# Order of the small work in the first two expert units of an attention and mixture-of-experts kernel

### What does this kernel compute?

```python
scores = softmax(x @ gate_w.T)
topk_w, topk_i = top_k(scores, 4)
topk_w = topk_w / (topk_w.sum(-1) + 1e-20)
buf  = the tokens of each expert, in order, at most CAP = 256      # [16, 256]
wbuf = their weights
xg   = xpad[buf]                                                   # gathered rows, 512 wide
gact = silu(einsum('ech,ehi->eci', xg, w_gate))                    # i = 352
mid  = gact * einsum('ech,ehi->eci', xg, w_up)
eout = einsum('eci,eih->ech', mid, w_down) * wbuf[..., None]
y    = zeros.at[buf].add(eout)
shared = silu(x @ sw_gate) * (x @ sw_up) @ sw_down
return y + shared
```

### What was edited?

In the first unit VectorE makes all low parts of the second expert's weights and rows ahead of the comparison for the third expert; TensorE no longer looks for the third expert's places there, and ScalarE rounds the second expert's rows before the second product. In the second unit TensorE finds the third expert's places behind the first column chunk and, behind the down matmuls of the first expert, finds the fourth expert's places and turns the third expert's rows. ScalarE rounds those rows behind its weighing, and VectorE puts the decoding and the small steps between the low parts of the weights. All other units keep their order.

```diff
--- before.py
+++ after.py
@@ -889,12 +889,18 @@
 
             def unit(e, k, before, next2):
                 expert_gu(e, k, 0)
+                if e == 1:
+                    slots(2)
                 expert_gu(e, k, 1)
-                if next2:
+                if next2 and e > 1:
                     slots(e + 2)
-                rows_t(e + 1, 1 - k)
+                if e != 1:
+                    rows_t(e + 1, 1 - k)
                 if before:
                     expert_down(e - 1, 1 - k)
+                if e == 1:
+                    slots(3)
+                    rows_t(2, 0)
                 expert_gu(e, k, 2)
 
             def last_unit(e, k):
@@ -1162,11 +1168,16 @@
                 e_silu(e, k, 0)
                 e_round(e, k, 0)
                 e_silu(e, k, 1)
+                if not before:
+                    round_rows(1, 1)
                 e_round(e, k, 1)
-                round_rows(e + 1, 1 - k)
+                if e > 1:
+                    round_rows(e + 1, 1 - k)
                 split_d(e, k)
                 if before:
                     weigh(e - 1, 1 - k)
+                if e == 1:
+                    round_rows(2, 0)
                 e_silu(e, k, 2)
 
             def last_unit(e, k):
@@ -1844,6 +1855,37 @@
                                    ALU.subtract)
                 dve.tensor_tensor(ed[k][0:EK[2], 2, 1, :], raw_d[k][0:EK[2], 2, :],
                                    ed[k][0:EK[2], 2, 0, :].bitcast(fp32), ALU.subtract).then_inc(ed_l, 1)
+
+            def first_unit():
+                low_w(1, 1, 0)
+                low_w(1, 1, 1)
+                e_middle(0, 0, 0)
+                low_w(1, 1, 2)
+                low_w(1, 1, 3)
+                e_low(0, 0, 0)
+                e_middle(0, 0, 1)
+                low_rows(1, 1)
+                one_hot(2)
+                e_low(0, 0, 1)
+                low_d(0, 0)
+
+            def second_unit():
+                e_middle(0, 0, 2)
+                low_w(2, 0, 0)
+                e_low(0, 0, 2)
+                decode(2, 0)
+                one_hot(3)
+                low_w(2, 0, 1)
+                e_middle(1, 1, 0)
+                low_w(2, 0, 2)
+                e_low(1, 1, 0)
+                e_middle(1, 1, 1)
+                low_w(2, 0, 3)
+                e_low(1, 1, 1)
+                low_d(1, 1)
+                decode(3, 1)
+                low_rows(2, 0)
+                values(4, 6)
 
             def unit(e, k, before, next2):
                 if before:
@@ -1911,8 +1953,9 @@
             values(2, 4)
             places(4, 10)
             chunk_sum(NG - 1, [1])
-            unit(0, 0, False, True)
-            for e in range(1, E - 2):
+            first_unit()
+            second_unit()
+            for e in range(2, E - 2):
                 unit(e, e % 2, True, True)
                 if e == 2:
                     places(10, E)
```

### What did one profiled run look like?

How to read it: one execution, slowest core, us unless ns; L and a number is a source line. 1 busy time by engine, 2 the same in 40 slices (tenths; PEclk the granted TensorE clock), 3 DMA queues, 4 the chain that set the end, 5 groups by cost and what they waited for, 6 DMA issues and landing times.

```text
span 614.1 us, 13734 instructions
## 1 busy us (share of the span) xinstructions
PE 590.7 (96%) x4421; PEld 553.5 (90%) x4421; DVE 485.2 (79%) x1279; ACT 290.9 (47%) x521; POOL 386.7 (63%) x501
## 2 busy tenths in 40 slices
PE   7978999999999999999999999899999999999993
PEld 6758999999999989989999898899999999999992
DVE  6999687679789789598699879989887888887730
ACT  3426334434434435345261344566655666656731
POOL 5989898778878788789771272177444333334342
PEclk9998999999999999999999999999999999999997
DMA  6666315226336235151340147788878888888543
GB/s 177 214 215 175 100 39 172 61 74 177 88 85 167 55 105 160 51 141 47 86 112 2 53 159 242 238 236 223 240 212 221 235 227 241 232 235 247 128 56 47
DMA packets 60364, 91.76 MB, mean 149 GB/s; under 512 B 4261, under 2 KB 36005, under 8 KB 60314
## 3 DMA queue, kind: packets, MB, share of 16 engines
q1 hardware_dynamic: 53040, 74.26, 40.0%
q0 software_dynamic: 7168, 16.78, 13.0%
q10 hardware_dynamic: 106, 0.08, 0.1%
HBM read 74.02 MB, written 17.08 MB: 148 GB/s over the span
## 4 chain that ended last, share of the span: by engine, by line
PE 79%; DVE 7%; issue 3%; POOL 3%; DMA 3%; ACT 2%; SPq 1%; DVEq 0%; POOLq 0%; ACTq 0%
PE gu L685 19%; PE gu L844 14%; PE yb L563 11%; PE mb L861 10%; PE gu L723 7%; PE yb L844 7%; PE mb L535 4%; PE yb L615 3%; PE yb L535 2%; POOL kv L1253 1%; DMA yo<-in_L_ffn_sw_down_dram 1%; DVE prod L1518 1%; DVE ew L1814 1%; PE yb L815 1%; DMA x_t<-in_x_dram 1%
## 5 line engine op out<-in xcount | busy, mean ns | idle before, releaser
L685 PE MATMUL gu<-xT,sw 128*128 128x256 f32 (+2 forms) x1104 | 136.5, 281 | 0.0
L685 PEld LDWEIGHTS gu<-xT,sw 128*128 128x128 f32 (+2 forms) x1104 | 131.9, 180 | 0.5 <-issue 0.2
L1253 POOL TENSOR_TENSOR kv<-kT 128x256 f32 (+3 forms) x232 | 106.4, 497 | 0.0
L1270 POOL TENSOR_TENSOR kvl<-kv,kvh 128x1440 fp32r<-128x1440 f32 (+1 forms) x27 | 85.1, 3150 | 25.7 <-ACT kvh L971 25.4
L1518 DVE TENSOR_TENSOR prod<-yb,qT 128x64 f32<-128x64 f32 (+10 forms) x272 | 74.3, 284 | 17.6 <-PE yb L615 12.0
L971 ACT ACTIVATE kvh<-kv 128x1440 fp32r<-128x1440 f32 (+1 forms) x27 | 36.4, 1347 | 78.4 <-POOL kv L1260 37.5
L1538 DVE TENSOR_REDUCE oT<-prod 128x256 f32<-128x2048 f32 x32 | 72.9, 2278 | 0.1
L563 PE MATMUL yb<-kvh,tlast 128*128 128x288 f32 x280 | 66.0, 297 | 0.0
L1520 DVE TENSOR_TENSOR prod<-yb,qT 128x96 f32<-128x96 f32 (+10 forms) x238 | 63.7, 268 | 0.0
L861 PE MATMUL mb<-ed,midh 128*128 128x512 f32 x180 | 57.4, 400 | 0.0
L1814 DVE TENSOR_TENSOR ew<-raw_w,ew 128x704 fp32r<-128x704 f32 x64 | 55.2, 882 | 0.3 <-ACT ew L1120 0.3
(11 more groups left out here) (218 smaller groups left out, 1323.8 us busy)
## 6 DMA issues: line engine op xcount, KB each, us to landing
raw_w<-in_L_ffn_w_gate_dram SPq DMA_DIRECT2D x16, 704.0 KB
raw_w<-in_L_ffn_w_up_dram SPq DMA_DIRECT2D x16, 704.0 KB
raw_d<-in_L_ffn_w_down_dram SPq DMA_DIRECT2D x16, 512.0 KB, 4.4
tlast<-toeplitz_taps SPq DMA_DIRECT2D x20, 384.0 KB, 3.5
tstep<-tap_steps SPq DMA_DIRECT2D x20, 256.0 KB, 4.1
c_t<-in_ctx_dram SPq DMA_DIRECT2D x16, 256.0 KB, 5.2
x_t<-in_x_dram SPq DMA_DIRECT2D x16, 256.0 KB, 5.2
normalised_tokens<-xn SPq DMA_DIRECT2D x16, 256.0 KB, 2.9
```

The lines of the kernel that those rows point to most:

```text
L685: last = pe.matmul(bank[0:m, u * GT:(u + 1) * GT], sw[:, c, a, col:col + m], xT[:, c, b, :], start=(c == 0 and (a, b) == PASSES[0]), stop= ...
L1253: last = pool.tensor_tensor(to[:, :, POFF[d]:POFF[d] + w], src[:, :, 0:w], src[:, :, d * B:HD * B], ALU.mult)
L1270: pool.tensor_tensor(kvl[:, s, 0:nb, :], kv[:, s, 0:nb, :], kvh[:, s, 0:nb, :].bitcast(fp32), ALU.subtract)\
```

### How fast was the old version?

| | |
|---|---|
| runs | 615.29, 615.86, 622.57 us, median 615.86 |
| profiled execution | 616.53 us, span 614.1 us |
| TensorE granted clock, mean | 0.992 |
| busy: TensorE, VectorE, ScalarE, GpSimd | 96%, 79%, 47%, 63% |
| chain that ended last | TensorE 79%, VectorE 7% |
| TensorE's waits from 360 us to the end | 1.4 us for the low part of weights (one wait), 0.2 us for gathered rows (one wait) |
| first, second, third expert's gate and up matmuls start at | 378.62, 390.41, 404.53 us |

### What happened to the run time?

The edit cost 0.61% of the run time.

The kernel after takes 619.78 us (median of 20 runs) against 615.81 us for the kernel before (20 runs): ratio 1.0061, 95% interval 1.0036 to 1.0087. It is slower by 3.8 to 4.0 us (by the ratio and by the medians). In the profiled executions the span grew from 614.1 to 617.1 us, at a mean granted clock of 0.992 in both.

What follows compares the result with a forecast made beforehand. The prediction took TensorE to bound the expert phase. The third expert starting 3.1 us late, with the 1.6 us gain already counted, put 615.9 plus about 3 at 618.8 us, range 615.2 to 620.6 us.

Steps and rivals of the forecast that it cites:

- TensorE bounds the expert phase, and the gain is at most 1.6 us: First two units: removing the 1.4 us wait for low parts and 0.2 us for rows gains at most about 1.6 us.
- The third expert's places come near 396 us, 7.2 us behind the forecast start of the second expert, and its rows land near 402, 13.2 us behind it: Second unit: one low part (0.88 us) and the low product delay decoding; rows land near 402, wanted at 400.1 us.
- VectorE's backlog sets the start of the third expert, near 407.6 us: End of second unit: VectorE's remaining steps end near 407.6 us, TensorE near 405.7; third expert starts 3.1 us late.
- The sum: Whole kernel: 615.9 us plus about 3, the third expert's lateness with the first gain included, gives 618.8 us.
- Later units give nothing back: Units after the third expert's start: full on TensorE, so none of the about 3 us lost is recovered.

### Why was the prediction right in sign and size, and where a step of it failed?

**The main cause.** The kernel after is slower, 619.78 us against 615.81, because the third expert's gathered rows come too late for TensorE. VectorE decodes where an expert's tokens lie (its places), GpSimd then issues the gather, and TensorE turns (transposes) the rows. These places were ready before TensorE even began the second expert (386.92 against 390.41 us) and are ready 6.5 us behind its start now. TensorE then waits 3.2 us for the rows (3.07 by the profile, ended by the DMA of `xg`), and works behind that wait at a granted clock of 0.50, which costs another 1.47 us. With all holds on the rows taken away (places decoded first, the fourth expert's comparison moved behind, weight loads started only when the rows had landed) the wait for its rows and the slow clock behind it vanished, and it started 25.80 us behind the first instead of 29.31; in the kernel before it was 25.91. That is shown for this distance only: the whole took 620.44 us, as a like wait came up for the fourth expert's rows. Nor was a kernel run that finds the third expert's places in the first unit again and keeps the rest of the change.

**TensorE bounds the expert phase, and the gain is at most 1.6 us.** Right. The second expert starts 10.17 us behind the first instead of 11.79, which is 1.62 us of gain. It needed the comparison out of the way of the low parts, as the forecast said.

**The third expert's places come near 396 us, 7.2 us behind the forecast start of the second expert, and its rows land near 402, 13.2 us behind it.** Near, but not for the reasons given. The places were ready 6.5 us behind the start. The terms that the forecast names (a low part of 0.88 us, a small product of 0.41 and 0.8 of decoding behind 392.7) add up to about 394.8, not 396.0; the measured 394.84 holds an earlier start (391.77) and a wait of 1.17 us for ScalarE that the forecast does not name. The rows were turned 14.0 us behind the start, and TensorE was ready for them at 10.8 instead of the 11.3 of the forecast. So a wait of 1.9 us was in the reckoning, and 3.2 us came.

**VectorE's backlog sets the start of the third expert, near 407.6 us.** This step failed. The third expert did start at 407.46, but VectorE's low rows had ended at 405.62. Against the start of the second expert the forecast had them end at 18.8 us and they ended at 17.3: 0.7 us because the places were ready sooner, 0.8 because the list behind them was shorter than reckoned. TensorE was held by its own late chunk. Besides the longer wait, a term that the sum did not have made it late: behind the idle time TensorE ran at half its clock. The turning took 1.62 us instead of 0.85 and the chunk 3.54 instead of 2.84. With 13 needless matmuls laid into the wait, the clock stayed at 1.00 and the third expert started 1.38 us sooner, though TensorE did more. The Trainium skill, "TensorE: Matmul & The Clock Gate", Part 1, says that the clock is gated between 1.2 and 2.4 GHz by how busy the engine has been. The trace agrees: 0.50 behind the idle stretch, 1.00 with that stretch filled.

The backlog is not nothing, though. VectorE could not begin the third expert's low rows before 404.08, behind a decoding. In the two runs in which the third expert started right behind these low rows, it did so 1.54 and 1.55 us behind their beginning. So, by an estimate from these figures, rows in time would have given the third expert at 405.6 us at the earliest in the kernel after, and at least 1.6 of the 3.4 us would have stayed lost.

**The sum.** In the traces the loss from the first to the third expert is 29.31 less 25.91, so 3.40 us. It is put together like this: 0.42 us for the small matmuls that moved from the first into the second unit, 3.21 of idle time and 1.47 of slow clock, less the 1.62 gained, less 0.08 of small differences. Forecast were 3.1 us and 618.8 us for the whole. That the total came so near is luck: a backlog put 1.5 us too late stood in for a wait put 1.3 us too short and a slow clock put at nothing.

**Later units give nothing back.** Right: from the start of the third expert to the end it is 209.6 us in both profiles. The spans differ by 3.0 us, which is the 3.4 us less the 0.47 us by which the first expert started earlier in this profile. The medians differ by 4.0 us; what makes up the 0.6 us beyond the 3.4 stays open.

**What held the rows.** Two limits of nearly equal height. The first is GpSimd, which ended its two gather instructions 11.5 us behind the start of the second expert; in the two runs with the weights held back in which TensorE still waited, the rows were turned 2.3 and 2.5 us behind that end. The second is the weight loads for the fourth expert, which were in flight at the same time: with them, gather instructions that ended at 9.7 or even 7.7 us behind the start still gave rows only at 13.4 to 14.3 us. So decoding 2.3 us sooner alone moved the rows by 0.3 us, holding the weights back alone by 0.2 us, both by 1.8 us, and both together with the comparison moved away by at least 3.6 us. The Trainium skill, "DMA: Bandwidth & Descriptors", section "Issuing engines are not separate DMA queues", says that transfers from all engines run on the same 16 DMA engines and interleave. The trace agrees: in the run with the places decoded first and the comparison moved behind, these engines were full while the rows were awaited, at a share of 1.05 and 381 to 387 GB/s, and with the weight loads out of the way as well the rows were there by 10.35 us instead of 13.41.

### What carries over to other kernels?

A short wait that is taken away ahead of one unit is worth only what the next unit leaves of it. Before work is moved from an early to a later unit, look at what hangs on it: here the places of the third expert fed a chain of decoding, gather instruction, transfer and turning. Its rows could be turned 14.0 us behind the start of the second expert, and at 10.35 us or sooner only with every hold taken away. When one edit at a time moves a landing by far less than it should (here 0.2 and 0.3 us where about 2 were expected), look for a second limit of the same height and take both away before calling either innocent. And count an idle stretch of TensorE with the slower work behind it: here 3.2 us of waiting cost 4.7 us.

### What did the runs show of the hardware that was not expected?

- Behind 3.2 us without matmuls the granted clock was 0.50 for some 3 us of the work that followed. In the three other runs with a wait near 3 us for these rows (2.76, 2.88 and 2.91 by the profile), turning, small matmuls and chunk together took 1.4 to 1.6 us longer than at full clock; behind 3.75 us they took 2.6 us longer. In two of these runs the clock fell only after work had begun again, so that a turning at full speed does not yet say that the chunk behind it is spared. Behind an idle 1.3 us, turning and chunk ran at a clock of 1.00.
- The first gather instruction on GpSimd took 2.27 us beside VectorE's comparison, 2.28 us with the DMA engines idle for most of it, and 0.99 us with the comparison moved away. The second began after the comparison had ended and took 1.63 us beside low parts of the weights, and 1.05 us in the run with the comparison moved away, also beside a low part; why it was slow stays open. With the places decoded first it was the second instruction that stood beside the comparison: it took 3.03 us, and 1.00 with the comparison moved away, while the first took 1.35 to 1.38 us either way. The Trainium skill, "SBUF — State Buffer", section "Who interferes with whom", says that an operation of VectorE with both inputs in SBUF contends with GpSimd's reads, and infers that it does not hold up the writing of descriptors. The measurement decides for this instruction: moving the comparison away made it faster. The low parts of the weights have both inputs in SBUF too, and one of them ran beside the 0.99 us. So that alone does not settle it. Which property of the comparison does it, and whether it is a read or a write of GpSimd that is held, was not tried.
- With all three holds on the third expert's rows taken away, the gather for the fourth expert stretched in its turn: its second instruction took 6.44 us beside a comparison and full DMA traffic. How much of that is either was not separated.
